# Neighbourhood attention layer: input and result with channels on partitions

**Trace summary.** How to read it: one execution, slowest core, us unless ns; L and a number is a source line. 1 busy time by engine, 2 the same in 40 slices (tenths; PEclk the granted TensorE clock), 3 DMA queues, 4 the chain that set the end, 5 groups by cost and what they waited for, 6 DMA issues and landing times.

```text
span 4410.1 us, 136683 instructions
## 1 busy us (share of the span) xinstructions
PE 4291.9 (97%) x53320; PEld 3082.4 (70%) x53320; DVE 3769.7 (85%) x7715; ACT 3660.2 (83%) x5377; POOL 3450.6 (78%) x4092
## 2 busy tenths in 40 slices
PE   5999999999999999999999999999999999999997
PEld 3677777767777777776777777777777767777775
DVE  5888888888888888888888888888888888888884
ACT  4888888888888888888888888888888888888884
POOL 2787887888788788888878878887887888788775
PEclk8999999999999999999999999999999999999998
DMA  4555555555555555555555555555555555555551
GB/s 118 130 137 144 136 139 139 141 140 138 140 140 137 143 136 139 139 139 140 138 144 135 138 141 139 140 138 142 136 138 139 140 139 139 141 139 137 140 134 51
DMA packets 593555, 600.06 MB, mean 136 GB/s; under 512 B 76558, under 2 KB 540560, under 8 KB 590352
## 3 DMA queue, kind: packets, MB, share of 16 engines
q1 hardware_dynamic: 592912, 591.32, 51.4%
HBM read 197.69 MB, written 135.40 MB: 76 GB/s over the span
## 4 chain that ended last, share of the span: by engine, by line
DVE 42%; PE 34%; issue 12%; POOL 11%; SPq 1%; ACT 1%; DMA 0%; POOLq 0%; DVEq 0%; ACTq 0%
PE ps L382 32%; DVE ln_u L777 8%; DVE ln_u L773 8%; POOL a_lo L1162 6%; DVE o_norm L882 6%; DVE ps L851 5%; POOL a_hi L1160 3%; DVE q_nat L818 2%; DVE y L845 2%; DVE recip L873 2%; DVE v_nat L832 2%; PE ps L406 2%; DVE o_lo L838 2%; DVE ln_u L770 1%; DVE maxima L857 1%
## 5 line engine op out<-in xcount | busy, mean ns | idle before, releaser
L1154 POOL TENSOR_TENSOR p_lo<-prob,p_hi 100x512 f16<-100x512 f32 x1024 | 1256.7, 1232 | 639.1 <-ACT p_hi L1072 639.1
L1071 ACT ACTIVATE prob<-ps 100x512 f32<-100x512 f32 x1024 | 613.6, 599 | 143.2 <-PE ps L382 141.8
L882 DVE TENSOR_TENSOR o_norm<-ps,recip 64x128 f32<-64x128 f32 x2048 | 591.3, 289 | 49.4
L1180 POOL TENSOR_TENSOR g_lo<-g,g_hi 128x512 f16<-128x512 f32 x512 | 595.9, 1164 | 41.0
L1072 ACT ACTIVATE p_hi<-ps 100x512 f16<-100x512 f32 x1024 | 617.2, 603 | 0.0
L382 PEld LDWEIGHTS ps<-v_win,p_hi 100*128 100x128 f16 x8192 | 484.7, 98 | 185.3 <-issue 15.3
L851 DVE TENSOR_REDUCE ps<-ps 128x8 f32<-128x800 f32 x512 | 509.5, 995 | 88.9 <-PE ps L382 84.8
L382 PE MATMUL ps<-w_hi,g_hi 128*128 128x256 f16 x2048 | 560.3, 274 | 0.0
L382 PE MATMUL ps<-w_lo,g_hi 128*128 128x256 f16 x2048 | 560.2, 274 | 0.0
L382 PE MATMUL ps<-w_hi,g_lo 128*128 128x256 f16 x2048 | 560.1, 273 | 0.0
L382 PE MATMUL ps<-v_win,p_hi 100*128 100x65 f16 x8192 | 516.5, 194 | 26.0 <-POOL p_lo L1154 15.8
(11 more groups left out here) (103 smaller groups left out, 11981.0 us busy)
## 6 DMA issues: line engine op xcount, KB each, us to landing
keys<-k_win SPq DMA_DIRECT2D x1536, 100.0 KB, 2.2
v_win<-v_rows SPq DMA_DIRECT2D x1024, 101.6 KB
queries<-q_nat SPq DMA_DIRECT2D x1536, 64.0 KB
v_rows<-v_nat SPq DMA_DIRECT2D x256, 260.0 KB, 5.6
xin<-in_x_dram SPq DMA_DIRECT2D x128, 512.0 KB, 4.5
out_dram<-y SPq DMA_DIRECT2D x256, 256.0 KB, 3.1
queries<-in_query_mask_dram SPq DMA_DIRECT2D x128, 160.0 KB
keys<-in_mlp_w_dram SPq DMA_DIRECT2D x2, 512.0 KB, 7.5
```

The lines of the kernel that those rows point to most:

```text
L882: s = v.tensor_tensor(o_norm[r, c], av[r, :, HD * e:HD * e + HD], recip[c % 2][r].to_broadcast([NQ, PAIRS, HD]), ALU.mult)
L1071: act.activation(prob[b][0:NK], ps[0:NK, B_ST + b, :], ACT.Exp, scale=INV * INV).then_inc(prob_ready, 1)
L1154: pool.tensor_tensor(p_lo[b][0:NK], prob[b][0:NK], p_hi[b][0:NK], ALU.subtract).then_inc(p_lo_ready, 1)
L1180: pool.tensor_tensor(g_lo[:, m, :], g32[:, m, :], g_hi[:, m, :], ALU.subtract).then_inc(g_lo_ready, 1)
```

**Old kernel.**

- time, median of 3: 4412.26 us (4411.27 to 4412.83)
- span of the profiled execution: 4410.1 us
- TensorE (PE) busy: 4291.9 us, 97%
- VectorE (DVE) busy: 3769.7 us, 85%
- ScalarE (ACT) busy: 3660.2 us, 83%
- GpSimd (POOL) busy: 3450.6 us, 78%
- xT from PSUM (line 767), 128x512: x256, 175.6 us, mean 686 ns
- y from PSUM (line 845), 128x512: x256, 177.0 us, mean 692 ns
- h from PSUM and xT (line 812), 128x512: x256, 187.4 us, mean 747 ns
- magnitude of h (line 770), 128x1024, in SBUF: x128, 92.7 us, mean 724 ns
- magnitude of x (line 770), 128x1024, in SBUF: x128, 207.9 us, mean 1624 ns

**Reference program.**

```python
h1 = n1_w * arcsinh(x) + n1_b
q, k, v = split(h1 @ qkv_w + qkv_b)            # 8 heads of 32
attn = softmax(q * k of the 3x3 neighbours)    # clipped at the borders
h = x + (attn @ v) @ proj_w + proj_b
h2 = n2_w * arcsinh(h) + n2_b
out = h + gelu(h2 @ mlp_w1 + mlp_b1) @ mlp_w2 + mlp_b2
```

**Patch.** x and the result have the layout (band, partition, channel group, token); the host code reorders them. x is loaded straight into xT, of which there are five instead of four. The scale of 16 on xT goes, so the projection's weights carry 4 instead of 16, the ones in v carry 4, and the sum of magnitude and root is a plain addition. The second MLP product has its weights stationary and 512 tokens moving; it no longer adds h. VectorE adds h instead when it reads the result, after b2 was added to h in place. Banks of v and of the second MLP product change, and with them the waits.

```diff
-V_BANK = [2, 1]
-OUT_BANK = [2, 0]
+V_BANK = [1, 2]
+OUT_BANK = [0, 2]
...
-                sp.dma_start(xin[:], x_rows[bass.ds(t * TOK, TOK)].rearrange("(k p) c -> p k c", p=P)).then_inc(x_in, 16)
+                sp.dma_start(xT[t % XT][:], x[t]).then_inc(x_in[t % XT], 16)
...
-            def x_matmuls(g):
-                for k in range(BLOCKS):
-                    s = pe.transpose(ps[:, X_BANK[g], k * P:(k + 1) * P], xin[:, k, g * P:(g + 1) * P], ident[:])
-                s.then_inc(pe_x, 1)
...
             def v_product(t, n):
-                if n == 0:
+                if n == 1:
                     pe.wait_ge(q_lo_ready, signals(t, G, 1))
-                elif has(t + 1):
-                    pe.wait_ge(xT_ready, signals(t + 1, G, 1))
-                else:
+                elif has(t - 3):
                     pe.wait_ge(h_ready, signals(t - 3, G, 2))
...
             def mlp_in(t, m):
                 if m == 0 and has(t - 1):
+                    pe.wait_ge(y_ready, signals(t - 1, 2, 2))
+                elif m == 0:
+                    pe.wait_ge(v_lo_ready, signals(t + 3, 2, 2))
+                elif m == 1 and has(t - 1):
                     pe.wait_ge(y_ready, signals(t - 1, 2, 1))
-                elif m == 0:
-                    pe.wait_ge(v_lo_ready, signals(t + 3, 2, 1))
-                elif m == 1 and has(t - 1):
-                    pe.wait_ge(y_ready, signals(t - 1, 2, 2))
...
-                for k in range(2):
-                    tok = slice((2 * n + k) * P, (2 * n + k + 1) * P)
-                    o = ps[:, OUT_BANK[n], k * C:(k + 1) * C]
-                    for g in range(G):
-                        pe.matmul(o[:, g * P:(g + 1) * P], h[par][:, g, tok], ident[:], start=(k == 0 and g == 0),
-                                  stop=False, is_transpose=True, skip_group_check=True)
-                    for m in range(MT):
-                        s = three(o, [g_[:, m, tok] for g_ in (g_hi, g_lo)], [w[:, m, :] for w in (w2_hi, w2_lo)],
-                                  False, m == MT - 1)
+                for m in range(MT):
+                    s = three(ps[:, OUT_BANK[g], :], [w[:, m, g * P:(g + 1) * P] for w in (w2_hi, w2_lo)],
+                              [g_[:, m, :] for g_ in (g_hi, g_lo)], m == 0, m == MT - 1)
...
-            def x_from_transposes(t, u, g):
-                v.wait_ge(pe_x, signals(t, G, g + 1))
-                v.tensor_scalar(xT[u][:, g, :], ps[:, X_BANK[g], :], WS, None, ALU.mult).then_inc(xT_ready, 1)
...
-                v.scalar_tensor_tensor(out=u, in0=u, scalar=INV, in1=root, op0=ALU.mult, op1=ALU.add).then_inc(s, 1)
+                v.tensor_tensor(u, u, root, ALU.add).then_inc(s, 1)
...
+            def h_plus_bias(t, par):
+                v.wait_ge(asinh2, signals(t, 1, 1))
+                for g in range(G):
+                    v.tensor_scalar(h[par][:, g, :], h[par][:, g, :], b2[:, g:g + 1], None, ALU.add).then_inc(hb_ready, 1)
...
-                v.scalar_tensor_tensor(out=y[n][:], in0=ps[:, OUT_BANK[n], :].rearrange("p (k c) -> p k c", c=C), scalar=INV,
-                                       in1=b2[:].rearrange("p (a c) -> p a c", a=1).to_broadcast([P, 2, C]),
+                v.wait_ge(hb_ready, signals(t, G, g + 1))
+                v.scalar_tensor_tensor(out=y[g][:], in0=ps[:, OUT_BANK[g], :], scalar=INV, in1=h[par][:, g, :],
                                        op0=ALU.mult, op1=ALU.add).then_inc(y_ready, 1)
...
                     if k == 3 and fill:
                         sign1(t + 3, (u + 3) % XT)
+                    if k == 3 and post:
+                        h_plus_bias(t - 1, old)
```

More of the change, by code:

```diff
@@ L40 @@
 INV = 1.0 / WS
+PS = 4.0
 M0 = 32
@@ L48 @@
 V_ROWS = PAD_ROWS + IMAGES * SIDE * SIDE + PAD_ROWS
-XT = 4
+XT = 5
 N_LOADS = 13 + 2 * PAIRS
 N_ZERO = 11
-V_BV, V_ALL = 8, 23
+V_BV, V_ALL = 8, 22
 Q_DMAS, K_DMAS, V_DMAS = 3 * HPG + 1, 3 * HPG, 2
@@ L64 @@
 Q_BANK = [2, 0]
-X_BANK = [1, 0]
-V_BANK = [2, 1]
-OUT_BANK = [2, 0]
+V_BANK = [1, 2]
+OUT_BANK = [0, 2]
 IN_BANK = [2, 0, 1, 2]
@@ L113, in build @@
           ident_c, ident16_c, key_marks_c, key_max_c, query_mask_c, out):
-    x_rows = x.rearrange("i r j c -> (i r j) c")
-    out_rows = out.rearrange("i r j c -> (i r j) c")
     v_rows = nc.dram_tensor("v_rows", (V_ROWS, 2 * VROW), F16).ap()
@@ L140, in build @@
         bp_in, bp = sb("bp_in", [P, G], F32), sb("bp", [P, G], F32)
-        b2 = sb("b2", [P, C], F32)
-        xin = sb("xin", [P, BLOCKS, C], F32)
+        b2 = sb("b2", [P, G], F32)
         xT = [sb(f"xT{i}", [P, G, TOK], F32) for i in range(XT)]
@@ L171, in build @@
         g_hi, g_lo = sb("g_hi", [P, MT, TOK], F16), sb("g_lo", [P, MT, TOK], F16)
-        y = [sb(f"y{i}", [P, 2, C], F32) for i in range(2)]
+        y = [sb(f"y{i}", [P, TOK], F32) for i in range(G)]
         stage = keys[:].rearrange("p i k -> p (i k)").bitcast(F32)
@@ L189, in build @@
         wscaled = stage[:, W_END:W_END + G * 3 * C]
-        ident_in, w_in, pads_in, marks_in, x_in, v_out = sem("ident_in"), sem("w_in"), sem("pads_in"), sem("marks_in"), sem("x_in"), sem("v_out")
+        ident_in, w_in, pads_in, marks_in, v_out = sem("ident_in"), sem("w_in"), sem("pads_in"), sem("marks_in"), sem("v_out")
+        x_in = [sem(f"x_in{i}") for i in range(XT)]
         q_in = [sem("q_in0"), sem("q_in1")]
@@ L197, in build @@
         zeroed, setup_v, setup_pe, keys_zeroed = sem("zeroed"), sem("setup_v"), sem("setup_pe"), sem("keys_zeroed")
-        pe_x, pe_q, pe_k, pe_v, pe_proj, pe_m1, pe_m2 = (
-            sem("pe_" + s) for s in ("x", "q", "k", "v", "proj", "m1", "m2"))
+        pe_q, pe_k, pe_v, pe_proj, pe_m1, pe_m2 = (
+            sem("pe_" + s) for s in ("q", "k", "v", "proj", "m1", "m2"))
         pe_s, pe_max, pe_st, pe_av, pe_ot = (sem("pe_" + s) for s in ("s", "max", "st", "av", "ot"))
-        xT_ready, h_ready, abs1, abs2, sum1, sum2 = (sem("dve_" + s) for s in ("xT", "h", "abs1", "abs2", "sum1", "sum2"))
+        h_ready, hb_ready, abs1, abs2, sum1, sum2 = (sem("dve_" + s) for s in ("h", "hb", "abs1", "abs2", "sum1", "sum2"))
         asinh1, asinh2, y_ready = (sem("dve_" + s) for s in ("asinh1", "asinh2", "y"))
@@ L259, in landed, with loaded @@
             return (band // 2) * (16 * dmas) + 16 * dmas if has(band) else 0
+        def loaded(t):
+            return 16 * (t // XT) + 16
         def run(step, first):
@@ L278, in _ @@
                 (bp_in[:], proj_b.rearrange("(g p) -> p g", p=P)),
-                (b2[:], bass.AP(mlp_b2.tensor, mlp_b2.offset, [[0, P], [1, C]])),
+                (b2[:], mlp_b2.rearrange("(g p) -> p g", p=P)),
             ]
@@ L288, in load_x @@
             def load_x(t):
-                sp.dma_start(xin[:], x_rows[bass.ds(t * TOK, TOK)].rearrange("(k p) c -> p k c", p=P)).then_inc(x_in, 16)
+                sp.dma_start(xT[t % XT][:], x[t]).then_inc(x_in[t % XT], 16)
+            for t in range(2):
+                load_x(t)
             sp.dma_start(ident[:], ident_c).then_inc(ident_in, 16)
-            load_x(0)
             for to, of in loads:
                 sp.dma_start(to, of, allow_slow_non_contiguous=True).then_inc(w_in, 16)
-            sp.wait_ge(pe_x, signals(0, G, G))
-            load_x(1)
+            for t in range(2, XT - 1):
+                load_x(t)
             def place_queries(t, par, b):
@@ L342, in store_y @@
                 sp.wait_ge(y_ready, signals(t, 2, n + 1))
-                dst = out_rows[bass.ds(t * TOK + n * 2 * P, 2 * P)]
-                sp.dma_start(dst.rearrange("(k p) c -> p k c", p=P), y[n][:]).then_inc(y_out[n], 16)
+                sp.dma_start(out[t][:, n], y[n][:]).then_inc(y_out[n], 16)
             sp.wait_ge(zeroed, N_ZERO)
@@ L357, in step @@
             def step(t, u):
-                par = u % 2
+                par = t % 2
                 if has(t + 1):
@@ L361, in step @@
                     place_keys(t + 1, 1 - par)
-                if has(t + 4):
-                    sp.wait_ge(pe_x, signals(t + 3, G, G))
+                if t >= 0 and has(t + 4):
+                    if has(t - 1):
+                        sp.wait_ge(h_ready, signals(t - 1, G, G))
                     load_x(t + 4)
@@ L415, in k_product @@
                 elif g == 0:
-                    pe.wait_ge(xT_ready, signals(t, G, 1))
+                    pe.wait_ge(v_lo_ready, signals(t - 1, 2, 1))
+                    pe.wait_ge(o_lo_ready, signals(t - 3, 2, 1))
+                else:
                     pe.wait_ge(v_lo_ready, signals(t - 1, 2, 2))
-                    pe.wait_ge(o_lo_ready, signals(t - 3, 2, 1))
                 k_matmuls(g)
@@ L433, in q_product @@
                 else:
-                    pe.wait_ge(xT_ready, signals(t, G, 2))
+                    pe.wait_ge(q_lo_ready, signals(t - 1, G, 2))
                 q_matmuls(g)
@@ L467, in turn @@
                     if has(t + 2):
-                        pe.wait_ge(v_lo_ready, signals(t + 2, 2, 2))
```

(107 more changed lines are left out.)

10 lines of the change are left out of this document (removed).

**Forecast.** The prediction took a balanced loop through TensorE and VectorE as the bound. With mlp_in about 0.45 us sooner a band, 128 bands give 58 us, opening and end some 8 us: 4345 us expected, range 4255 to 4400 us.

**Effect.** The edit hardly moved the run time (-0.26%).

The changed kernel takes 4402.53 us (median of 6 runs), the kernel before 4412.02 us in the runs beside it. The ratio is 0.9974, 95% interval 0.9963 to 0.9986: 9.5 us less, 0.07 us a band, where the prediction had 67 us.

What follows compares the result with a forecast made beforehand.

Steps and rivals of the forecast that it cites:

- The loop: Through TensorE and VectorE, 33.5 us a band: VectorE runs almost without a gap from tile 2's reciprocal to the second y.
- The two are balanced: TensorE and VectorE in the band's loop; TensorE waits only 0.17 us in the band, for a_lo.
- The work removed: On TensorE, eight transposes of x and eight of h go: 2.2 us a band.
- The wait from the new banks: First product of mlp_in now needs the second y, ending about 2017.04; TensorE, ready at 2015.2, waits nearly 2 us.
- The step that failed: On VectorE, without the two xT evictions, the sum from 2006.05 could start about 2004.7: 1.35 us less.
- The forecast's own terms: Second y ends at 2018.27 - 1.35 + 0.12; mlp_in, waiting for it, starts about 0.4 to 0.5 us sooner.
- Opening and end: Outside the steady bands, a shorter opening and end give some 8 us more.
- The second result: On VectorE, the two results become reads of two tensors, some 0.06 us more each.
- The bias on h: New on VectorE after the sign of x: 0.36 us a half, perhaps twice that beside GpSimd.
- The forecast's way to a slower kernel: Bias and GpSimd's copies slow each other before a_lo, wait for y grows 0.8 us a band: 4450 us; slower, chance 0.10.

**Why the prediction was wrong.**

The main cause of the measured outcome: TensorE did not set the period before, and the change of banks put a new wait on the loop that now does. The first product of mlp_in, the first MLP product, now waits for VectorE's second result (y), 1.67 us in one band and 205.9 us in the trace. That wait put alone into the old kernel cost 111 us (4523.1 against 4412.1 us); the old banks put back into the changed kernel gained 37.5 us (4365.0 against 4402.5 us), and with the bias on h moved behind the last tile as well it took 4337.6 us. Against that stands what VectorE's stretch up to the second result lost, and that was half of what was forecast.

Point by point:

- The loop. The forecast said that the time is set by a loop over VectorE and TensorE, not by TensorE's 97%. Right: the old kernel without its eight transposes of h a band (0.88 us of TensorE) took 4410.1 us, ratio 0.9996 (0.9986 to 1.0006). "The two are balanced" was too kind to TensorE: before, the k product was held by a_lo, the low part of its input from GpSimd, for 0.32 us, of which the trace printed 0.17.
- The work removed. 2.2 us a band forecast; busy time fell by 267 us, 2.1 us a band. Right.
- The wait from the new banks. Forecast nearly 2 us, measured 1.67 us, plus 0.67 us for the row maxima that was not forecast. Right in mechanism and near in size.
- The step that failed: the forecast let VectorE's sum of magnitude and root for h start where the first xT eviction had started, 1.35 us sooner, and shortened everything behind it by as much. From the reciprocal of tile 2 to the end of the second result, VectorE was to go from 15.41 us to 14.18 us; it took 14.77. The freed 1.35 us was not usable in full, since the sum then waits 0.85 us for ScalarE's exponential, which the two xT evictions had hidden. The trace of before had the row: the exponential ended at 2005.44, so that the sum that started at 2006.05 could not come much more than 0.5 us sooner.

```profile
2004.38 1.06 ACT L1002 ACTIVATE ln_s<-ln_s 128x1024 f32<-128x1024 f32 x1
```

- The sum itself lasted 2.05 us and not 1.22; the forecast put that growth at nothing. And the magnitude of x, which nobody touched, fell from 1.66 to 0.69 us. So -1.35 + 0.85 + 0.83 - 0.97 = -0.64 us where -1.23 was forecast.
- The size of the miss. The forecast's own terms give -1.23 + 0.85 = -0.38 us a band, which it took as 0.45 less; the measured band has -0.64 + 0.90 - 0.34 = -0.08. The 0.34 us between the start of mlp_in and the next reciprocal, of which 0.32 is a_lo's hold on the k product, now gone, was a gain that the forecast did not have. The difference of 0.37 us is 47 us over 128 bands. Opening and end gave the 8 us that were forecast, and the halved clock, which was not forecast, took 6.8 us in the trace.
- The clock. Four times in the trace of the changed kernel the granted TensorE clock fell from 2.4 to 1.2 GHz, each time within 0.13 us of the end of the 1.66 us wait for the second result, and the band took 1.69 us more. The kernel with the sum in its old form has six such bands, at the same wait. None of the kernels in which that wait is shorter or gone has one in steady state, so this too goes with the new wait. Why these bands and not the others is not shown.
- The second result was to cost 0.06 us more for reading two tensors. Wrong and small: 691 ns after, 692 before, when it already read two.
- The bias on h. Estimated at 0.36 us a half, perhaps twice that; its two halves took 0.47 and 0.82 us, on average 663 ns. In the changed kernel TensorE hardly waits for the tile normalised after it (4.6 us in total); with the banks back it does, 91.8 us, and to move the bias gained 27 us. The forecast's way to a slower kernel, in which the bias and GpSimd's copies slow each other before a_lo, did begin: that stretch of GpSimd grew from 3.64 to 3.88 us. But a_lo still ended 0.4 us before the k product, so it cost nothing here.

Why the sum grew and the magnitude shrank fits what GpSimd does at that moment. The form of the instruction is not the reason: with the multiply-and-add form back, the kernel took 4402.5 us with the group's mean at 1897 ns. For the sum of h, whose start always fell after that of GpSimd's subtraction for g_lo, five traces line up by the overlap: 0.14 us of overlap, 1.22 us long (before); 0.46 us, 1.53 us (before with the wait for the second result); 0.59 us, 1.66 us (banks back); 0.97 us, 2.05 us (changed); 0.99 us, 2.07 us (dead transposes added). The sign of h does the same when a p_lo has started ahead of it: 0.04 us of overlap, 1.21 us long (changed); 0.39 us, 1.47 us (banks back); 0.86 us, 1.93 us (dead transposes added). That last one is the whole of the 0.72 us a band by which sixteen dead transposes on TensorE slowed the changed kernel (4485.5 against 4402.5 us), although TensorE had 1.4 us of waiting left. GpSimd's row of before that ended as the sum (2006.05) began, and of after that ran into it (2000.21):

```profile
2005.03 1.16 POOL L1180 TENSOR_TENSOR g_lo<-g,g_hi 128x512 f16<-128x512 f32 x1
```

```profile
2000.02 1.16 POOL L1144 TENSOR_TENSOR g_lo<-g,g_hi 128x512 f16<-128x512 f32 x1
```

Overlap alone does not slow VectorE; which of the two starts second does. In the trace of before the sign of h started first, and a p_lo started 0.48 us into it. The sign kept its 1.22 us, and the p_lo took 1.75 us. The magnitude of x, which started while that late p_lo still ran, took 1.66 us:

```profile
2010.54 1.22 DVE L777 SCALAR_TENSOR_TENSOR ln_u<-h,ln_s 128x1024 uint32<-128x1024 uint32 x1
2011.67 1.66 DVE L770 TENSOR_SCALAR ln_u<-xT 128x1024 uint32<-128x1024 uint32 x1
```

```profile
2011.02 1.75 POOL L1154 TENSOR_TENSOR p_lo<-prob,p_hi 100x512 f16<-100x512 f32 x1 [0.76 <-ACT p_hi L1072]
```

In the changed kernel that p_lo ends at 2005.56, as the sign begins, and the magnitude after it takes 0.69 us.

The Trainium skill, GPSIMD Engine Reference, section Specifications, says that GpSimd's SBUF interfaces are shared with VectorE and that they contend with VectorE's instructions that have two SBUF inputs or run in a two-port mode. The traces agree: the sum and the sign have two SBUF inputs and stretch by up to 0.85 and 0.72 us. No run kept GpSimd idle to isolate the contention, so it rests on these overlaps.

**What to carry to other kernels.**

Where engines close a loop, work removed from one of them is worth only what the tightest leg gives; follow every leg (here the second result, the low part of a, ScalarE's exponential) from one band to the next, since the second tightest takes over after a few tenths of a microsecond. Before letting an instruction start sooner, look at every engine it waits for, not only at the work taken away in front of it. A reordering of PSUM banks is a change of the waits: ask which read-out each product now needs, and put it against the time of that read-out. Durations of VectorE's SBUF instructions read from one schedule do not hold in another: look at what GpSimd runs beside them in both, and which starts first.

**What the runs showed of the hardware.**

- Where a GpSimd subtraction and a VectorE instruction on SBUF overlap, the one that started second pays, nearly one for one: 0.83 us more for 0.83 us more of overlap in the sum, while the subtraction that had started first kept its 1.16 us.
- It holds the other way round: a p_lo that started 0.48 us after VectorE's sign of h took 1.75 us, one that started 0.16 us after it (the old kernel with the wait for the second result) 2.07 us, and the sign kept 1.21 to 1.22 us in both. In all these cases the second ends 1.0 to 1.1 us (p_lo, the sum, the sign) or 0.56 us (the magnitude of x) after the first, a little less than it takes alone (1.16, 1.22 and 0.69 us).
- VectorE's magnitude of x and the bias on h, which have one tensor input, take part as well: 1.66 instead of 0.69 us behind a p_lo, and GpSimd's a_hi 0.80 instead of 0.61 us when it starts 0.15 us after the bias.
- After a wait of 1.66 us in each band, the granted TensorE clock fell from 2.4 to 1.2 GHz in 4 of 117 bands (6 in the kernel with the sum's old form); each such band was 1.69 us longer.
- A wait printed in front of a matmul can be too short: 0.17 us printed, 0.32 us by the distance of starts to the case without a wait.
